# Alternating expert blocks of 128 and 256 rows, gathers three blocks ahead, and one table for x1, s1 and the sums

**Trace summary.** The page is one execution under the profiler, slowest core; times in us unless marked ns, Lnnn a source line. Parts: engine busy times, 40 slices in busy tenths (PEclk is TensorE's granted clock), DMA queues, the critical chain, the costliest instruction groups (busy, mean ns, idle before and its releaser), DMA issues.

```text
span 1436.3 us, 17118 instructions
## 1 busy us (share of the span) xinstructions
PE 1219.5 (85%) x6189; PEld 1046.8 (73%) x6189; DVE 712.0 (50%) x1634; ACT 549.9 (38%) x1087; POOL 438.2 (31%) x389
## 2 busy tenths in 40 slices
PE   6976798998999897647389999999999899988873
PEld 5855677877777776636378888888888788877762
DVE  5086565655756566685774645645631110106621
ACT  5232333333333333434026556556533332323311
POOL 1013322112112124430242333333332243435455
PEclk9687999999999999757569999999999999999887
DMA  9400132322323224342322434435455897798642
GB/s 351 164 0 0 55 95 95 91 91 89 97 87 103 66 80 152 121 137 99 134 80 85 164 99 162 160 100 164 156 183 164 284 315 246 260 313 314 234 157 81
DMA packets 104229, 209.29 MB, mean 146 GB/s; under 512 B 14074, under 2 KB 88220, under 8 KB 99024
## 3 DMA queue, kind: packets, MB, share of 16 engines
q1 hardware_dynamic: 81920, 161.65, 31.9%
q0 software_dynamic: 22224, 46.54, 11.9%
HBM read 165.19 MB, written 43.13 MB: 145 GB/s over the span
## 4 chain that ended last, share of the span: by engine, by line
PE 56%; DVE 12%; DMA 7%; issue 6%; ACT 6%; POOL 4%; POOLq 0%; ACTq 0%; SPq 0%; DVEq 0%
PE PS L994 13%; PE PS L984 11%; PE PS L917 5%; PE PS L836 4%; DMA xg<-xn_dram,token_of 4%; PE PS L876 3%; PE PS L814 3%; DMA sums<-y,sum_to 3%; PE PS L889 2%; PE PS L886 2%; PE PS L824 2%; PE PS L959 2%; PE PS L945 2%; PE PS L857 2%; PE PS L792 1%
## 5 line engine op out<-in xcount | busy, mean ns | idle before, releaser
L984 PE MATMUL PS<-xgT,WE 128*128 128x256 f32 (+1 forms) x1280 | 264.4, 363 | 7.8 <-ACT hT L1838 6.6
L994 PE MATMUL PS<-WE,hT 128*128 128x256 f32 x1152 | 261.8, 386 | 0.0
L984 PEld LDWEIGHTS PS<-xgT,WE 128*128 128x128 f32 x1280 | 226.0, 193 | 41.3 <-ACT hT L1838 12.6
L994 PEld LDWEIGHTS PS<-WE,hT 128*128 128x128 f32 x1152 | 221.8, 194 | 30.4
L1838 ACT ACTIVATE hT<-PS,WE 128x256 f32<-128x256 f32 (+1 forms) x320 | 141.6, 453 | 196.0 <-PE PS L984 192.0
L1598 DVE TENSOR_TENSOR y<-PS,WE 128x512 f32<-128x512 f32 (+1 forms) x40 | 25.5, 638 | 341.2 <-PE PS L994 332.7
L1973 POOL DMA_INDIRECT sums<-y,sum_to x72 | 106.1, 1473 | 237.0 <-DVE y L1604 150.5
L1724 ACT ACTIVATE prob<-sc 128x512 f32<-128x512 f32 x64 | 40.3, 630 | 175.0 <-DVE sc L1227 100.6
L1956 POOL DMA_INDIRECT xg<-xn_dram,token_of x72 | 85.0, 1180 | 28.2 <-issue 20.9
L1867 POOL DMA_INDIRECT rows<-xn_dram,token_of x40 | 42.7, 1067 | 159.2 <-PE PS L865 154.5
L917 PE MATMUL PS<-XT,Wf 128*128 128x256 f32 x384 | 89.1, 390 | 2.5 <-DMA Wf<-wf_dram 1.9
(11 more groups left out here) (256 smaller groups left out, 1987.0 us busy)
## 6 DMA issues: line engine op xcount, KB each, us to landing
WE<-in_experts SPq DMA_DIRECT2D x40, 2180.0 KB, 9.2
X<-in_x SPq DMA_DIRECT2D x16, 512.0 KB, 7.4
xn_dram<-XN SPq DMA_DIRECT2D x8, 1024.0 KB, 7.3
wgt<-in_w_gate SPq DMA_DIRECT2D x32, 256.0 KB, 3.0
wgt<-in_w_up SPq DMA_DIRECT2D x32, 256.0 KB, 3.4
wgt<-in_w_down SPq DMA_DIRECT2D x32, 256.0 KB, 2.6
xs<-xs_dram SPq DMA_DIRECT2D x16, 512.0 KB, 12.0
sums<-S POOLq DMA_DIRECT2D x1, 4352.0 KB, 22.0
```

What stands on the lines that cost most here:

```text
L984: m = e.matmul(PS[:, FIRST_H_BANK + nth % HR, 0:rows], W1[n % WR][:, k, c * P:(c + 1) * P], xgT[:, n % 2, k, 0:rows], start=k == 0, stop=k ...
L994: m = e.matmul(PS[:, u.bank, j * D:(j + 1) * D], hT[:, n % 2, c, j * P:(j + 1) * P], W2[n % WR][:, c, :], start=c == 0, stop=c == KF - 1)
```

**Old kernel.**

| | before |
|---|---|
| median of 3 runs | 1453.31 us |
| the profiled execution | 1438.1 us, span 1436.3 us |
| granted TensorE clock, mean | 0.904 |
| busy: PE, PEld | 1219.5 us (85%), 1046.8 us (73%) |
| busy: DVE, ACT, POOL | 712.0 (50%), 549.9 (38%), 438.2 us (31%) |
| L984 W1 product, L994 W2 product | 264.4 us, 261.8 us |
| L1838 gelu | 141.6 us |
| L1973 scatter to the sums, starts on POOL | 72, of 1473 ns |
| L1956 gather of token rows, starts on POOL | 72, of 1180 ns |

**Computes.**

```python
gate_scores = jax.nn.softmax(x @ Wg + bg, axis=-1)
topk_scores, topk_idx = jax.lax.top_k(gate_scores, TOP_K)      # 2 of 8
topk_scores = topk_scores / (jnp.sum(topk_scores, axis=-1, keepdims=True) + 1e-08)
onehot = jax.nn.one_hot(topk_idx, NUM_EXPERTS, dtype=x.dtype)
combine_w = jnp.einsum('bsk,bske->bse', topk_scores, onehot)
output = jnp.zeros_like(x)
for e in range(NUM_EXPERTS):
    h = jax.nn.gelu(x @ W1[e] + b1[e])                           # 256 -> 1024
    y = h @ W2[e] + b2[e]                                        # 1024 -> 256
    output = output + y * combine_w[..., e:e + 1]
...
x = x + s * _silu(output)
```

**Change tried.** The 8 blocks of 128 rows alternate with 8 of 256 (18 large, then small, large, ..., then 6 large); the slots keep their place in the index tables through `SLOT_AT`. The gathers of token rows have four buffers and are started three blocks ahead. `IN_ORDER` is six blocks from the end. x1, s1 and the sums of a token lie side by side in one table of 3 KB per token, so that one gather per 128 rows (`xs_of`) takes the place of two; the buffer `so_far` is gone, `xs_of` has two buffers instead of three, `fin` five instead of six. The plain loads of x1 and s1 begin at block 18 instead of 26, x1 or s1 of one pass a block. In the plan the first of a block's two passes stands ahead of its W1 product, and the second ahead of `final`; store_final comes after the loop for all, and the last block is no longer scattered to the sums. A pass works in `sums_of` and leaves `gate_of` free for the next tanh. The numbers by which a pair is told to be a token's first or second follow the new order of blocks (not shown).

```diff
 E1, F1, TOPK = 8, 1024, 2
 PAIR_SLOTS, SINGLE_SLOTS, PAIRS_BEFORE = T * TOPK // (2 * P), E1, 18
-SLOT_TILES = [2] * PAIRS_BEFORE + [1] * SINGLE_SLOTS + [2] * (PAIR_SLOTS - PAIRS_BEFORE)
-SLOT_AT = [*range(0, 2 * PAIRS_BEFORE, 2), *range(2 * PAIR_SLOTS, 2 * PAIR_SLOTS + SINGLE_SLOTS),
-           *range(2 * PAIRS_BEFORE, 2 * PAIR_SLOTS, 2)]
+MIXED = range(PAIRS_BEFORE, PAIRS_BEFORE + SINGLE_SLOTS)
+SLOT_TILES = [2] * PAIRS_BEFORE + [1, 2] * SINGLE_SLOTS + [2] * (PAIR_SLOTS - MIXED.stop)
+SLOT_AT = [*range(0, 2 * MIXED.start, 2), *[at for n in MIXED for at in (2 * PAIR_SLOTS + n - MIXED.start, 2 * n)],
+           *range(2 * MIXED.stop, 2 * PAIR_SLOTS, 2)]
 NSLOT = len(SLOT_TILES)
 TILES1 = sum(SLOT_TILES)
...
-XR = 3
+XR = 4
 YR = 6
 ROW_GROUPS = [(k, t) for t in range(0, NT, ROWS_AT_ONCE) for k in range(TOPK)]
 DX = D + E1
-XS_AT = PAIRS_BEFORE + SINGLE_SLOTS
-IN_ORDER = NSLOT - 8
+XS_AT = PAIRS_BEFORE
+IN_ORDER = NSLOT - 6
 PASS_AT_ONCE = 2
-STORE_AT = IN_ORDER + QUARTERS // PASS_AT_ONCE + 1
-FR, SR1, PR1 = 6, 3, 3
+FR, SR1, PR1 = 5, 2, 3
...
-    for n in range(2):
+    for n in range(XR - 1):
         add("load_rows1", n)
     add("nyq_turn")
...
-    unstored = list(range(IN_ORDER, NSLOT))
+
+    def passes(n):
+        return range(QUARTERS)[PASS_AT_ONCE * (n - IN_ORDER):][:PASS_AT_ONCE] if n >= IN_ORDER else ()
+
     for n in range(NSLOT):
         ch = n + 1
-        if n + 2 < NSLOT:
-            add("load_rows1", n + 2)
-        if n >= IN_ORDER:
-            for q in range(QUARTERS)[PASS_AT_ONCE * (n - IN_ORDER):][:PASS_AT_ONCE]:
-                add("load_pass", q)
+        if n + XR - 1 < NSLOT:
+            add("load_rows1", n + XR - 1)
+        for q in passes(n):
+            add("load_pass", q)
+        for q in passes(n - 1)[:1]:
+            add("pass", q)
         add("w1", n)
         if n + 1 < NSLOT:
             add("xg_turn", n + 1)
-        passing = range(QUARTERS)[PASS_AT_ONCE * (n - 1 - IN_ORDER):][:PASS_AT_ONCE] if n > IN_ORDER else ()
+        for q in passes(n - 1)[1:]:
+            add("pass", q)
         if n > IN_ORDER:
             add("final", n - 1)
-        for q in passing:
-            add("pass", q)
         if ch + 2 < CHUNKS:
             add("spectra", ch + 2)
         if ch < CHUNKS:
             add("magnitudes", ch + 1)
         if ch - 1 < CHUNKS:
             add("inverse", ch - 1)
-        for q in passing:
-            add("store_pass", q)
-        add("y1_out", n)
+        if n + 1 < NSLOT:
+            add("y1_out", n)
         if IN_ORDER <= n + 1 < NSLOT:
             add("load_sums", n + 1)
+        for q in passes(n - 1):
+            add("store_pass", q)
         if n + WR < NSLOT:
             add("load_weights", n + WR)
-        if XS_AT <= n < XS_AT + QUARTERS:
-            add("load_xs", n - XS_AT)
-        if n >= STORE_AT:
-            for _ in range(2):
-                add("store_final", unstored.pop(0))
-    for n in unstored[:-1]:
+        if XS_AT <= n < XS_AT + 2 * QUARTERS and n < IN_ORDER:
+            add("load_xs", *divmod(n - XS_AT, 2))
+    for n in range(IN_ORDER, NSLOT - 1):
         add("store_final", n)
     add("final", NSLOT - 1)
     add("store_final", NSLOT - 1)
...
-    xn_dram, sums = dram("xn_dram", (T, DX)), dram("sums", (T + 2 * P, D))
+    xn_dram, table = dram("xn_dram", (T, DX)), dram("table", (3 * T + 2 * P, D))
     wf_dram = dram("wf_dram", (P, 3 * KD * (D + 1)))
-    xs_dram = dram("xs_dram", (T, 2 * D))
+    of_token = table[0:3 * T, :].rearrange("(t h) d -> t (h d)", h=3)
     x_view = a["x"].rearrange("(t p) d -> p t d", p=P)
-    xs_view = xs_dram.rearrange("(t p) (h d) -> p h t d", p=P, h=2)
+    xs_view = table[0:3 * T, :].rearrange("(t p h) d -> p h t d", p=P, h=3)
     x1_view = xs_view[:, 0, :, :]
     xn_view = xn_dram.rearrange("(t p) d -> p t d", p=P)
     out_view = out.rearrange("(t p) d -> p t d", p=P)
-    sums_view = sums[0:T, :].rearrange("(t p) d -> p t d", p=P)
+    sums_view = xs_view[:, 2, :, :]
...
-    xg = place("xg", [P, XR, 2, DX])
+    xg = [place(f"xg{i}", [P, 2, DX]) for i in range(XR - 1)]
...
-    so_far = place("so_far", [P, 2, 2, D])
+    xg.append(place(f"xg{XR - 1}", [P, 2, DX]))
...
-    xs_of = place("xs_of", [P, SR1, 2, 2 * D])
+    xs_of = place("xs_of", [P, SR1, 2, 3 * D])
     fin = place("fin", [P, FR, 2, D])
...
-                        w.wait_ge(so_far_in[i], 16 * sum(SLOT_TILES[IN_ORDER + (n - IN_ORDER) % 2:n + 1:2]))
+                        w.wait_ge(xs_of_in[i], 16 * sum(SLOT_TILES[IN_ORDER + (n - IN_ORDER) % SR1:n + 1:SR1]))
                         e.scalar_tensor_tensor(out=y1[:, n % YR, j, :], in0=y1[:, n % YR, j, :],
-                                               scalar=slot_w[:, i, j:j + 1], in1=so_far[:, i, j, :], op0=ALU.mult,
+                                               scalar=slot_w[:, i, j:j + 1], in1=xs_of[:, i, j, 2 * D:3 * D], op0=ALU.mult,
                                                op1=ALU.add).then_inc(y_summed, 1)
             elif what == "pass":
                 q, = at
                 i = q % PR1
                 w.wait_ge(gated_pass, q + 1)
-                e.scalar_tensor_tensor(out=gate_of[:, :, :], in0=gate_of[:, :, :], scalar=1.0, in1=sums_of[:, i, :, :],
+                e.scalar_tensor_tensor(out=sums_of[:, i, :, :], in0=gate_of[:, :, :], scalar=1.0, in1=sums_of[:, i, :, :],
                                        op0=ALU.add, op1=ALU.mult).then_inc(gate_step, 1)
                 w.wait_ge(gate_step, 2 * q + 1)
                 w.wait_ge(x_in[q], 80)
-                e.tensor_tensor(gate_of[:, :, :], gate_of[:, :, :], xs[q][:, 1, :, :], ALU.mult).then_inc(gate_step, 1)
+                e.tensor_tensor(sums_of[:, i, :, :], sums_of[:, i, :, :], xs[q][:, 1, :, :], ALU.mult).then_inc(gate_step, 1)
                 w.wait_ge(gate_step, 2 * q + 2)
-                e.scalar_tensor_tensor(out=xs[q][:, 0, :, :], in0=gate_of[:, :, :], scalar=0.5, in1=xs[q][:, 0, :, :],
+                e.scalar_tensor_tensor(out=xs[q][:, 0, :, :], in0=sums_of[:, i, :, :], scalar=0.5, in1=xs[q][:, 0, :, :],
                                        op0=ALU.mult, op1=ALU.add).then_inc(pass_ready, 1)
...
-                w.wait_ge(pass_ready, q)
+                if q:
+                    w.wait_ge(gate_step, 2 * q - 1)
...
-        e.dma_start(sums.rearrange("(p r) d -> p r d", p=P),
-                    S[:, 0:1, :].to_broadcast([P, NT + 2, D])).then_inc(sums_zeroed, 16)
+        e.dma_start(table[0:3 * T, :].rearrange("(p r h) d -> p r h d", p=P, h=3)[:, :, 2, :],
+                    S[:, 0:1, :].to_broadcast([P, NT, D])).then_inc(sums_zeroed, 16)
+        e.dma_start(table[3 * T:, :].rearrange("(p r) d -> p r d", p=P),
+                    S[:, 0:1, :].to_broadcast([P, 2, D])).then_inc(sums_zeroed, 16)
...
+                    if n == XR - 1:
+                        wait_rows_known(w)
...
-                        out=sums, out_offset=bass.IndirectOffsetOnAxis(ap=sum_to[:, tile:tile + 1], axis=0),
-                        in_=y1[:, n % YR, j, :], in_offset=None, bounds_check=T + 2 * P - 1, oob_is_err=True,
+                        out=table, out_offset=bass.IndirectOffsetOnAxis(ap=sum_to[:, tile:tile + 1], axis=0),
+                        in_=y1[:, n % YR, j, :], in_offset=None, bounds_check=3 * T + 2 * P - 1, oob_is_err=True,
                         compute_op=ALU.add if n < IN_ORDER else ALU.bypass).then_inc(y1_out, 16)
             elif what == "load_sums":
                 n, = at
                 w.wait_ge(rows_ready, 1)
                 wait_sums(w, n - 1)
-                w.wait_ge(y_summed, sum(SLOT_TILES[:n - 1]))
+                r = n % SR1
+                wait_attn1_end(w)
+                w.wait_ge(x1_saved, 16 * QUARTERS)
+                if n - SR1 >= IN_ORDER:
+                    w.wait_ge(fin_ready, n - SR1 - IN_ORDER + 1)
                 for j in range(SLOT_TILES[n]):
                     tile = SLOT_AT[n] + j
                     e.indirect_dma_start(
-                        out=so_far[:, n % 2, j, :], out_offset=None, in_=sums[0:T, :],
+                        out=xs_of[:, r, j, :], out_offset=None, in_=of_token,
                         in_offset=bass.IndirectOffsetOnAxis(ap=token_of[:, tile:tile + 1], axis=0), bounds_check=T - 1,
-                        oob_is_err=False).then_inc(so_far_in[n % 2], 16)
-                if n >= IN_ORDER:
-                    r = n % SR1
-                    wait_attn1_end(w)
-                    w.wait_ge(x1_saved, 16 * QUARTERS)
-                    if n - SR1 >= IN_ORDER:
-                        w.wait_ge(fin_ready, n - SR1 - IN_ORDER + 1)
-                    for j in range(SLOT_TILES[n]):
-                        tile = SLOT_AT[n] + j
-                        e.indirect_dma_start(
-                            out=xs_of[:, r, j, :], out_offset=None, in_=xs_dram,
-                            in_offset=bass.IndirectOffsetOnAxis(ap=token_of[:, tile:tile + 1], axis=0), bounds_check=T - 1,
```

(45 more changed lines are left out.)

5 lines of the change are left out of this document (2 added, 3 removed).

**Predicted.** TensorE should set the pace towards the end, about 14.2 us a block of 256 rows. Waits and clock 33, plus tail 12, minus loop 16, give 29 us: 1453 becomes 1424 us, between 1402 and 1444.

**After the run.** Faster: a run takes 3.9% less time than it did.

The kernel became faster. Ten executions each, median 1414.21 us (1384.4 to 1418.89) against 1449.97 us (1439.29 to 1459.96), a quotient of 0.975 and a difference of 35.8 us. The ratio is 0.9605, 95% interval 0.9528 to 0.9682; it counts only the executions within 1.5% of the fastest, two of the changed kernel's ten. The same kernel measured again gave 0.9814 (0.9709 to 0.9920), with medians of 1411.3 us (four) and 1444.96 us (seven).

A forecast was written before the change was run, and what follows sets the result against it.

The forecast's parts named there:

- Gathers one block earlier remove 30 us of waits for rows: From 850 us on: up to 14 us of slack per gather removes 30 of TensorE's 35.2 us of waits for gathered rows.
- The loop costs four blocks 4 us each, 16 us lost: Blocks finished alone: TensorE waits for the scatter, gather, add loop, an 18.6 us turn; about 4 us in each of four.
- The granted clock gives back 3 us: TensorE from 850 us on: some 3 us of granted clock come back with the removed waits for rows.
- The tail falls from 24 to 12 us: Behind the last matmul: only one block's stores should remain, so about 24 us become about 12, saving 12.
- the 35 us of waits: TensorE from 850 us on: 35.2 us in seven waits for gathered rows, of which 30 were taken as removed.
- 60 us in the mixed stretch: Alternating small and large blocks: if crowded DMA queues stretch chained scatters to 15 us, 16 blocks lose some 60 us, about 1480 us.

**Why the prediction was right in its direction and wrong in its size and its reasons.**

**The main cause.** Before, TensorE was held up in the last eight blocks by a loop through memory: a block's rows are scattered into the sums, the next block's sums gathered behind that, added, and scattered again. A turn that the gathered sums held up took 18.6 to 18.8 us, against the 14.2 us of TensorE's products in a block. All else that GpSimd, ScalarE and VectorE do for these blocks queues behind the loop, and whichever of them TensorE needs next shows the wait. In the kernel before it was the gather of the next rows: it stands on GpSimd behind the gather of the sums, which started at 1276.65 us when the scatter had landed (timeline, the first two of the three long waits):

```profile
1283.31 1.25 POOL L1956 DMA_INDIRECT xg<-xn_dram,token_of  x1 [0.31 <-issue]
...
1291.30 1.11 PE L970 MATMUL PS<-const,xg 128*128 128x128 f32 x4 [6.05 <-DMA xg<-xn_dram,token_of]
1292.20 8.80 PE L994 MATMUL PS<-WE,hT 128*128 128x256 f32 x32
...
1331.80 1.11 PE L970 MATMUL PS<-const,xg 128*128 128x128 f32 x4 [9.63 <-DMA xg<-xn_dram,token_of]
1332.70 9.03 PE L994 MATMUL PS<-WE,hT 128*128 128x256 f32 x32
```

Three of the eight blocks took 22.7, 26.5 and 27.5 us for it. The other 8.1 us of waits for rows stood among the small blocks. The change takes the stretch from the first W1 to the last W2 product from 668.1 to 632.3 us (631.5 in a second profile), 36 us. In steps: six instead of eight blocks in the loop, alone in the kernel before, 13.3 us (to 654.8); the alternation of block sizes, with the single table, the plain loads and the rest of the change that wasn't undone by itself, 8.4 us (to 646.4; the alternation and the place of the plain loads, undone alone in the changed kernel, cost 8.1); the longer lead of the gathers, the passes ahead of the finishing and the one gather instead of two, 14.5 us together, of which any two gave nearly all: undone singly in the changed kernel they cost 2.0, 1.3 and 2.3 us, where two profiles of the same kernel differ by 0.8. No run changed the length of a turn by itself: that the loop is what holds the engines is read from the waits and from what fewer blocks in it brought.

**Gathers one block earlier remove 30 us of waits for rows: this step failed.** The waits did go, 35.2 to 0 us. But the row that a wait names was the place where it showed, not what it was worth. With gathers three blocks ahead in the old kernel (and one buffer of finished rows fewer, to make room) the waits for rows were 3.0 us, but TensorE stood 24.9 us for gelus instead, 9.45 us of them next to a wait for the missing buffer. The stretch fell by 11.4 us, only 4.0 of them in the last eight blocks, and the median not at all (1446.72 against 1444.96 us). And with gathers two blocks ahead the changed kernel kept its gain, a stretch of 633.9 us. The prediction said itself that the late gathers hid the loop, and still booked their waits as a gain in full and the loop as a loss of 16.

**The loop costs four blocks 4 us each, 16 us lost: right in its mechanism, too large.** ScalarE's tanh of a pass does wait for the sums (29.5 us in four waits) and does hold TensorE; measured were 6.5 us of waits in the last six blocks and some 9 us in their length, 5.9 of them in one block. A turn took 17.2 us in the mean, not 18.6; the first, of 20.7 us, cost TensorE 0.2 us.

**The granted clock gives back 3 us: right in its mechanism, somewhat small.** The pages of the profiles show 261.8 us for the W2 products before and 255.2 us after, but 264.4 and 267.0 us for the W1 products, as the waits that are left stand ahead of these: 20 of them took 6.27 us instead of 4.58 behind a wait of 3.93 us. Together that gives back 4.0 us. Before, the three long waits were followed by W2 products of 8.80, 9.03 and 8.27 us instead of 7.07, and a wait of 4.04 us among the small blocks by 16 matmuls of 5.30 us instead of 3.62; after the change no group of 32 W2 matmuls is longer than 7.07. The Trainium skill ("TensorE: Matmul & The Clock Gate", section "HAM oscillation — how this bites in real kernels") describes waits for a DMA that send the clock down, so that the next tile's matmuls start slow; this trace agrees, with 1.7, 2.0 and 1.2 us lost behind waits of 6.05, 9.63 and 11.41 us.

**The tail falls from 24 to 12 us: this step failed too.** It went from 25.1 to 23.6 us (24.6 in a second profile). The prediction had only the last block's stores left behind the last matmul, as fewer blocks are finished alone and one gather takes the place of two. But all transfers that GpSimd starts stand in one order, and the stores stand behind the gather for the last block, which waits for the scatter of the block before it (timeline of GpSimd in the changed kernel):

```profile
1377.00 1.03 POOL L1978 DMA_INDIRECT table<-y,sum_to  x1 [5.96 <-DVE y L1608]
1378.33 1.14 POOL L1978 DMA_INDIRECT table<-y,sum_to  x1 [0.30 <-issue]
1381.69 1.05 POOL L1993 DMA_INDIRECT xs_of<-table,token_of  x1 [2.21 <-DMA table<-y,sum_to]
1383.04 1.03 POOL L1993 DMA_INDIRECT xs_of<-table,token_of  x1 [0.31 <-issue]
1384.38 1.02 POOL L2005 DMA_INDIRECT out<-fin,out_to  x1 [0.30 <-issue]
...
1399.07 0.98 POOL L2005 DMA_INDIRECT out<-fin,out_to  x1 [0.30 <-DMA out<-fin,out_to]
```

The last matmuls end at 1383.0 us; the first of twelve stores starts 1.4 us later, and at 1.3 us each they run to 1400 us, though the last block's rows are ready at 1391.5. No run changed their place alone; in the kernel with eight blocks finished alone, whose stores begin before the last blocks, the tail was 20.1 us. The loop ends in the tail as well.

**The alternation.** The prediction counted it among the 35 us of waits and feared 60 us in the mixed stretch, as each scatter waits for the one before. TensorE was busy 50.00 of 50 us in each window from 1100 to 1300 us; the fear didn't come true, and the 8 us are about the waits among the small blocks before (4.04, 1.64, 0.43 and 1.95 us); the lead of the gathers alone, in the old kernel, brought 7.4 us ahead of the last eight blocks, so the two do in part the same. The Trainium skill ("DMA: Bandwidth & Descriptors", section "Rules for kernel authors") has an accumulating DMA wait for the earlier one's semaphore, as this kernel does; its price here was hidden by an average of 10.7 us of products a block.

**The sum.** 29 us were forecast: +33 for waits and clock, +12 for the tail, -16 for the loop. Measured were 36 us in the stretch and about 1 in the tail: the tail's gain didn't come, the loop took less, and what the waits were worth depended on the loop. That these errors partly cancelled is luck. The medians agree with 36 (1414.21 against 1449.97). The ratio of 0.9605 stands for 57 us, which puts the time below the forecast range. It compares 1384.4 and 1400.88 us with ten executions of the kernel before that hold no early one (1439.29 to 1459.96 us); among 27 others of that kernel four took 1423.32 to 1424.63 us. The fastest of each kernel, 1423.32 and 1384.4 us, are 38.9 us apart, again near 37. What the ratio has above that isn't in the stretch that the change acts on nor in the tail.

**What to carry to other kernels.**

A wait in the profile names what came last, not what holds the stretch: if several engines wait in turn for one slow loop, removing the wait that shows moves it to the next engine, so measure the loop's turn, where the loop itself sets it, against the work it must hide behind before booking a wait as a gain. Shortening such a loop's run, here six blocks instead of eight, pays where giving slack to one of its customers doesn't; and of several kinds of slack not all are needed (here two of three). When a kernel's first half scatters by more than the effect, compare the stretch that the change acts on, not whole times.

**What the runs showed of the hardware.**

The part ahead of the second layer's products differed by up to 38.6 us between profiles (first W1 product at 725.7 to 764.3 us, in two kernels with the same code up to there), with granted clocks of 1.00 against 0.91 and 0.93 between 300 and 500 us, at 91 to 92% busy in both. The Trainium skill's word that TensorE runs at 1.2 or 2.4 GHz depending on recent activity ("Trainium Architecture — The Big Picture", section "What this means for kernel authors") fits the long gaps, behind which the W2 products took up to 9.03 us instead of 7.07; why the clock differs between executions at the same busy share is left open.

Rows of 3 KB, gathered into the same number of partitions, made the add wait 26.8 us in five waits, and rows of 1 KB, started first with the 3 KB rows behind them, 23.8 us: rows three times as long added 3.0 us to these waits, with the DMA engines' share at 0.85 from 1300 to 1350 us and 0.44 behind that.
